# Building the attention stage's block-diagonal v tiles on GpSimd from a dense load, in place of a scattered DMA

## The chip, the cores and the metric

One core of a Trainium2 chip runs the whole program. A core has TensorE (PE: matrix products, with weight loads beside them), VectorE (DVE), ScalarE (ACT), GpSimd (POOL), and SyncE (SP), which here only issues DMAs; ACT issues DMAs too. The engines run their own instruction streams in order and meet at semaphores. The metric is the time of one execution on the device in microseconds: 3269.79 us, the median of 3 runs (3267.46 to 3278.07). Everything is float32.

## The reference

`x` is 8 images of 56 x 56 pixels with 128 channels. Two residual blocks follow each other: `x = x + conv(groupnorm(x))`, with a long convolution done by Fourier transforms, and `x = x + attention(groupnorm(x))`. The change touches only the second, whose core for each token is:

```python
q, k, v = xs @ Wq.T, xs @ Wk.T, 2 * (xs @ Wv.T)       # as 8 heads of 16
q, k, v_h = l2norm(q), l2norm(k), l2norm(v)
attn_head = softmax(einsum('bnhd,bngd->bnhg', v_h, v_h))  # 8 x 8 per token
q = einsum('bnhg,bngd->bnhd', attn_head, q)
k = einsum('bnhg,bngd->bnhd', attn_head, k)
attn = softmax(einsum('bnhd,bnhe->bnde', k, q))           # 16 x 16 per token
out = einsum('bnhd,bnde->bnhe', v, attn)
```

The attention is between the 8 heads of one token, not between tokens. There are 8 x 3136 = 25,088 tokens.

## The kernel before, in words

The program runs stages one after the other: weights, normalisation and projection of the first block, the taps, the convolution (the longest stage), its output projection, then `attend`, then `project_heads`. Only `attend` changes, beside one more constant tile loaded at the start.

**Units and blocks.** `attend` works in 112 units of 224 tokens (`NU`). Two units make a block of 448 tokens (`NB` = 56), the grain at which q, k and v are projected, normalised, and stored to DRAM by the first half of the stage. That half runs 8 units ahead (`AU`) of the second half, which reads the data back in another layout and does the attention.

**The small matrices.** Each token's 8 x 8 and 16 x 16 products are far smaller than TensorE, so tokens are packed block-diagonally. The tile `v_blocks` (`vb`, a ring of 3) is [128, 14, 2, 64]: of its 64 columns in a partition only the 8 of that partition's slot hold values, the rest are zero. The zeros are set once, at the start of the stage, by POOL; after that DMAs write only the slots, 8 values (32 B) at a time. These are 8 DMAs per unit: 4 issued by SP (`turn`, L1117) and 4 by ACT (`turn_half`, L1274).

**PE's order in unit i** (`round_of`): `scores(i)` (L1171, the v times v products), `logits(i-1)` (L1182), the projections of unit i+8 (L1161), `mix(i)` (L1195, the head softmax times q and k), and `outputs(i-1)` (L1206), which reads `v_blocks` again.

**What lies between the products.** ACT takes the exponential of the scores (`exp_s`, L1280), DVE multiplies it by a mask of blocks (`mask`, L1361, writes `e_blocks`), and only then can `mix(i)` run. ACT then takes the exponential of the logits (`exp_l`, L1286), and DVE sums, inverts and multiplies (`divide`, L1378 to L1384, writes `p_norm`), before `outputs(i-1)`. DVE does after that: `weigh(i)` (L1367, L1372), the normalisation of a later block (`normalize_q` at even i: L1345 and L1339; `normalize_kv` at odd i: L1339 and L1354), `leave(i-1)` (L1389), `squares` (L1329), and at odd i `clamp` (L1335), before it comes to `mask(i+1)`. POOL has one large instruction per unit, `spread_k` (L1134), which waits for ACT's `k_mixed`, and at even i a small copy (L1141).

**The other queues.** At even i ACT also stores a block (`store_heads`, L1263 and L1264) and takes square roots (`root`, L1257). The root and the exponential need different activation tables, and so at each change ACT loads one. SP loads `qk_rows` (L1120) and `xn_in` (L1106) for each unit.

The order on every engine is written out by hand; no planner or pool decides it. Three constants of the stage matter: `RING = 3` buffers of `v_blocks`, `qk_rows` and `xn_in`; the wait on `o_ps` that lets a buffer of `v_blocks` be filled again when `outputs` has read it; and the number of `sem_inc` instructions on PE ahead of its loop, 82, which only shifts where the loop's code lies.

Of the kernel before, what the change touches and what calls it, by code (L numbers as in the profile page):

```python
# [67 lines left out]
def load_weights(nc, t, k):  # L68


    with ExitStack() as ctx:
# [954 lines left out]
def attend(nc, t, k):  # L1026
# [21 lines left out]
    with ExitStack() as ctx:
# [30 lines left out]
        in_loaded = [sem(f"in_loaded{m}") for m in range(RING)]  # L1079
        cleared, k_r, qkv_ps, qkv_read = sem("cleared"), sem("k_blocks_ready"), sem("qkv_ps"), sem("qkv_read")  # L1080
# [73 lines left out]
        def _(pe):  # L1154
# [31 lines left out]
            def mix(i, m):  # L1186
# [23 lines left out]
            def round_of(c, j):  # L1210
                i = c * RING + j
                if unit(i):
                    scores(i, j, c + 1)
# [5 lines left out]
                if unit(i):  # L1219
                    mix(i, j)  # L1220
# [4 lines left out]
            for _ in range(82):  # L1225
# [13 lines left out]
        def _(act):  # L1239
# [26 lines left out]
            def turn_half(u):  # L1266
                m, n = u % RING, u // 2
                if u < RING:
                    act.wait_ge(cleared, m + 1)
                else:  # L1270
                    act.wait_ge(o_ps, u - RING + 1)
                act.wait_ge(st_stored[n % 2], 32 * (n // 2 + 1))
                for q in range(4):
                    act.dma_start(v_block(u, 1, q), v_rows(u)[1, q]).then_inc(in_loaded[m], 16)  # L1274

# [28 lines left out]
            for u in range(RING):  # L1304
                turn_half(u)
            for i in range(NU + 1):
                if i >= RING - 1 and unit(i + 1):
                    turn_half(i + 1)
                if unit(i):
                    exp_s(i)  # L1310
                if unit(i - 1):
# [5 lines left out]
                if i % 2 == 0 and i and i // 2 + AHEAD - 2 < NB:  # L1317
                    store_heads(i // 2 + AHEAD - 2)
# [168 lines left out]
def build(nc, t):  # L1487
    scratch(nc, t)
    with ExitStack() as ctx:
# [10 lines left out]
        k.same4, k.same8 = sb("same_of_4", [128, 4]), sb("same_of_8", [128, 64])  # L1500
# [77 lines left out]
```

## Time and profile before

| what | value |
|---|---|
| the profiled execution's own time | 3278.07 us |
| its span on the core | 3276.3 us |
| median of 3 runs | 3269.79 us |
| PE busy | 2894.7 us (88%) |
| DVE busy | 1921.5 us (59%) |
| ACT busy | 1252.0 us (38%) |
| POOL busy | 571.2 us (17%) |

The share of busy time is a mean over stages. By the windows of the trace, `attend` lies between 2020 and about 3145 us of the span, and from 2115 to 3033 us it is in a steady state. "Idle before" in a list of instructions is the time the engine stood still ahead of them, and what follows `<-` is what ended that time. A duration that is longer than another of the same instruction and shape holds a stall inside the instruction. PEclk is the granted clock of TensorE as a part of 2.4 GHz; it takes two values, 1.0 and 0.5.

### The profile page before, as it was taken

The numbers are of one execution on the slowest core, as the hardware profiler recorded it, in microseconds if no ns is written. First come the engines' busy times: TensorE is split into PE (matmuls) and PEld (weight loads), VectorE is DVE, ScalarE is ACT, GpSimd is POOL, SyncE is SP. The second block draws the span as 40 slices with busy tenths as digits, with TensorE's granted clock in tenths as the row PEclk, the third lists the DMA queues.
The fourth block names the chain that finished last, engine by engine and source line by source line (L and its number), as shares of the span: only waits on it lengthen the run. The fifth ranks groups of instructions, "written<-read, shape, count | busy, mean of one in ns | idle before, by whom it ended". The sixth has DMA issues, their size and how long they took to land. (4 is left out here: it accounts for less than half of the span.)

```text
span 3276.3 us, 145314 instructions
## 1 busy us (share of the span) xinstructions
PE 2894.7 (88%) x62769; PEld 2144.3 (65%) x62769; DVE 1921.5 (59%) x3276; ACT 1252.0 (38%) x2841; POOL 571.2 (17%) x473
## 2 busy tenths in 40 slices
PE   5777898999999999999999895688888888888789
PEld 5554268766666666666666342477777777777779
DVE  4453542466666666666666574476666666666533
ACT  3454452422222222222222443455555555555300
POOL 0000020022222222222222122111111111111100
PEclk7778799999999999999999998899999999999889
DMA  5877000012111211211121993455555555555446
GB/s 141 218 232 216 3 2 1 6 45 47 44 44 45 46 44 44 46 45 44 44 47 41 396 401 158 86 85 89 89 86 87 90 87 85 93 87 86 73 127 202
DMA packets 1032899, 315.48 MB, mean 96 GB/s; under 512 B 872434, under 2 KB 1018415, under 8 KB 1028655
## 3 DMA queue, kind: packets, MB, share of 16 engines
q1 hardware_dynamic: 503186, 176.24, 22.4%
q10 hardware_dynamic: 529564, 137.33, 18.5%
q8 instruction: 85, 1.39, 0.2%
q14 instruction: 64, 0.52, 0.0%
HBM read 157.66 MB, written 155.75 MB: 96 GB/s over the span
## 5 line engine op out<-in xcount | busy, mean ns | idle before, releaser
L845 DVE TENSOR_TENSOR terms<-spec,ps_z 112x456 f32<-112x456 f32 x1024 | 575.0, 623 | 404.4 <-PE ps_z L728 404.4
L738 PEld LDWEIGHTS ps_q<-inv_w,prod 112*57 112x57 f32 x16384 | 450.9, 133 | 174.6 <-issue 172.2
L738 PE MATMUL ps_q<-inv_w,prod 112*57 112x56 f32 x16384 | 484.3, 217 | 1.2 <-DVE prod L851 1.2
L826 POOL TENSOR_TENSOR prod<-terms 112x456 f32<-112x456 f32 x256 | 297.7, 1163 | 1000.6 <-DVE terms L845 1000.6
L728 PE MATMUL ps_z<-x_half,fwd_w 120*112 120x456 f32 x1024 | 458.4, 570 | 0.0
L783 ACT ACTIVATE q_half<-ps_q 121x448 f32<-121x448 f32 x255 | 139.2, 546 | 827.1 <-PE ps_y L746 827.1
L1134 POOL TENSOR_TENSOR k_blocks<-k_mixed,same_of 128x896 f32<-128x896 f32 x112 | 188.2, 1680 | 858.9 <-ACT k_mixed L1295 858.9
L1206 PE MATMUL ps_o<-p_norm,v_blocks 128*64 128x64 f32 x6272 | 238.2, 242 | 46.2 <-DVE p_norm L1384 46.1
L1361 DVE TENSOR_TENSOR e_blocks<-s_exp,same_of 128x896 f32<-128x896 f32 x112 | 122.3, 1092 | 240.4 <-ACT s_exp L1280 240.4
L1206 PEld LDWEIGHTS ps_o<-p_norm,v_blocks 128*64 128x64 f32 x6272 | 221.8, 155 | 59.3 <-DVE p_norm L1384 58.7
L728 PEld LDWEIGHTS ps_z<-x_half,fwd_w 120*112 120x112 f32 x1024 | 160.4, 176 | 121.9 <-issue 106.1
L1195 PEld LDWEIGHTS ps_l<-qk_rows,e_blocks 64*64 64x64 f32 x6272 | 108.0, 137 | 178.4 <-issue 178.4
L1171 PE MATMUL ps_s<-v_blocks 128*64 128x64 f32 x6272 | 211.3, 227 | 12.7 <-DMA v_blocks<-v_heads 12.0
L1195 PE MATMUL ps_l<-qk_rows,e_blocks 64*64 64x64 f32 (+1 forms) x6272 | 118.9, 223 | 114.6 <-DVE e_blocks L1361 112.5
L1182 PE MATMUL ps_l<-q_mixed,k_blocks 32*64 32x64 f32 x12544 | 213.9, 219 | 5.7 <-issue 4.6
L1161 PE MATMUL ps_qkv<-weights,xn_in 128*112 128x384 f32 x448 | 180.0, 526 | 36.3 <-issue 24.4
L1171 PEld LDWEIGHTS ps_s<-v_blocks 128*64 128x64 f32 x6272 | 201.2, 143 | 14.2 <-DMA v_blocks<-v_heads 13.2
L1182 PEld LDWEIGHTS ps_l<-q_mixed,k_blocks 32*64 32x64 f32 x12544 | 197.6, 133 | 14.2 <-issue 5.1
L1280 ACT ACTIVATE s_exp<-ps_s 128x896 f32<-128x896 f32 x112 | 102.7, 917 | 263.7 <-issue 226.1
L720 PEld LDWEIGHTS ps_x<-fwd_h,v_in 56*56 56x56 f32 x8192 | 130.0, 128 | 91.9 <-issue 91.8
L720 PE MATMUL ps_x<-fwd_h,v_in 56*56 56x57 f32 x8192 | 163.9, 218 | 4.7 <-DMA v_in<-conv_in 3.9
L851 DVE TENSOR_TENSOR prod<-terms 112x456 f32<-112x456 f32 x256 | 161.9, 632 | 8.8
(135 smaller groups left out, 4276.2 us busy)
## 6 DMA issues: line engine op xcount, KB each, us to landing
qk_heads<-st_qk ACTq DMA_DIRECT2D x56, 476.0 KB, 4.1
qk_rows<-qk_heads SPq DMA_DIRECT2D x112, 238.0 KB
conv_in<-v_sb ACTq DMA_DIRECT2D x112, 224.0 KB, 3.3
v_in<-conv_in SPq DMA_DIRECT2D x512, 49.0 KB
conv_out<-y_sb ACTq DMA_DIRECT2D x512, 49.0 KB
y<-conv_out SPq DMA_DIRECT2D x8, 1792.0 KB, 13.5
x_in<-in_x SPq DMA_DIRECT2D x8, 1568.0 KB, 9.4
shortcut<-short ACTq DMA_DIRECT2D x8, 1568.0 KB, 6.3
```

The costliest lines, as they stand in the source:

```text
L720: last = pe.matmul(ps_x[64 * ri:64 * ri + SIDE, r, c * NF:(c + 1) * NF], v_in[b % 2][rows, c * SIDE:(c + 1) * SIDE], k.fwd_h[rows, ri * NF ...
L728: last = pe.matmul(ps_z[b % 2][x][0:NFFT, 0:PC], k.fwd_w[:, x, :], x_half[b % 2][:].rearrange("p r x -> p (r x)"), start=True, stop=True)
L738: last = pe.matmul(ps_q[64 * ri:64 * ri + NF, c * SIDE:(c + 1) * SIDE], prod[b % 2][:, x, c * NF:(c + 1) * NF], k.inv_w[:, x, ri * SIDE:(r ...
L826: pool.tensor_tensor(prod[b % 2][:, 1, :], terms[b % 2][:, 2, :], terms[b % 2][:, 3, :], ALU.add).then_inc(prod_i_r, 1)
L845: last = dve.tensor_tensor(terms[b % 2][:, x, :], k.spec[0:NFFT, s, bass.ds(c * CC, CC), :].rearrange("p c f -> p (c f)"), ps_z[b % 2][z][ ...
L851: dve.tensor_tensor(prod[b % 2][:, 0, :], terms[b % 2][:, 0, :], terms[b % 2][:, 1, :], ALU.subtract).then_inc(prod_r, 1)
L1134: pool.tensor_tensor(kb[:], bcast(km[i % 2][:], 3, 4), bcast(bcast(k.same4[:], 1, HD), 1, GU), ALU.mult).then_inc(k_r, 1)
L1161: pe.matmul(ps_qkv[j][0:TB, 0:3 * CH], xn[m][:, j * TB:(j + 1) * TB], k.w[:, WQ:WQ + 3, :].rearrange("p a c -> p (a c)"), start=True, stop ...
L1171: last = pe.matmul(to, vb[m][:, g, a, :], vb[m][:, g, a, :], start=True, stop=True)
L1182: last = pe.matmul(ps_l[half:half + 64, s // 2, g * HD:g * HD + 64], kb[rows, g].rearrange("p d m -> p (d m)"), qm[rows, g:g + 4, :], star ...
L1195: last = pe.matmul(ps_l[half:half + 64, g % 2, at:min(at + 64, 512)], eb[rows, g, :], strided(qk[m][rows], g * QKW, [[1, min(64, 512 - at) ...
L1206: last = pe.matmul(ps_o[64 * r:64 * r + 64, g * HD:g * HD + 64], vb[m][:, g, r, :], pn[:, a, g:g + 4, :], start=True, stop=True)
```

## The change

`v` is no longer scattered by DMA into zeroed block tiles. It is loaded densely into a new tile `v_dense` (`vd`, a ring of `NV` = 4, one per block, [128, 56, 8]), by 8 DMAs per block, all on SP. POOL then writes a whole `v_blocks` tile, zeros included, by multiplying the dense tile, read 8 times over, with a mask `slot_of_8` that is 1 in a partition's own slot (`spread_v`, one per unit, 128 x 1792 elements). ACT issues no loads any more. `store_heads` moves on ACT from behind `leave_mix` to between `exp_s` and `exp_l`. The wait for `qk_rows` moves on PE from `scores` to `mix`.

```diff
-        def v_block(u, a, q):
-            at8 = (4 * a + q) * HEADS
-            return vb[u % RING][64 * a + q:64 * a + 64:4, :, :, at8:at8 + HEADS]
...
+            def load_v(n):
+                if n >= NB:
+                    return
+                if n >= NV:
+                    sp.wait_ge(vb_r, 2 * (n - NV) + 2)
+                sp.wait_ge(st_stored[n % 2], 32 * (n // 2 + 1))
+                v = t.VT[n * 2 * UT:(n + 1) * 2 * UT].rearrange("(x a q) (d h) -> a q d x h", q=4, a=2, h=HEADS)
+                for a in range(2):
+                    for q in range(4):
+                        sp.dma_start(vd[n % NV][64 * a + q:64 * a + 64:4], v[a, q]).then_inc(v_loaded[n % NV], 16)
+
+            def load_qk(u):
                 m, n = u % RING, u // 2
                 if u < RING:
-                    sp.wait_ge(cleared, m + 1)
+                    sp.wait_ge(cleared, 1)
                 else:
-                    sp.wait_ge(o_ps, u - RING + 1)
+                    sp.wait_ge(o_r, u - RING + 1)
                 sp.wait_ge(st_stored[n % 2], 32 * (n // 2 + 1))
-                for q in range(4):
-                    sp.dma_start(v_block(u, 0, q), v_rows(u)[0, q]).then_inc(in_loaded[m], 16)
...
             for w in range(AU + 1):
                 load_xn(w)
+            load_v(0)
             for u in range(NU):
-                turn(u)
+                load_qk(u)
                 load_xn(u + AU + 1)
+                if u % 2 == 0:
+                    load_v(u // 2 + 1)
...
+            def spread_v(u):
+                n, g0 = u // 2, u % 2 * 2 * GU
+                if u % 2 == 0:
+                    pool.wait_ge(v_loaded[n % NV], 128 * (n // NV + 1))
+                if u >= RING:
+                    pool.wait_ge(o_ps, u - RING + 1)
+                pool.tensor_tensor(vb[u % RING][:].rearrange("p g r (m h) -> p (g r) m h", h=HEADS),
+                                   bcast(vd[n % NV][:, g0:g0 + 2 * GU], 2, 8),
+                                   bcast(k.slot8[:].rearrange("p (m h) -> p m h", h=HEADS), 1, 2 * GU), ALU.mult).then_inc(vb_r, 1)
...
             for m in range(RING):
-                pool.memset(qk[m][:, GU:, :], 0.0)
-                pool.memset(vb[m][:], 0.0).then_inc(cleared, 1)
+                last = pool.memset(qk[m][:, GU:, :], 0.0)
+            last.then_inc(cleared, 1)
             for n in range(AHEAD - 1):
                 copy_norm(n)
+            spread_v(0)
+            spread_v(1)
             for i in range(NU):
                 spread_k(i)
+                if i + 2 < NU:
+                    spread_v(i + 2)
                 if i % 2 == 0 and i // 2 + AHEAD - 1 < NB:
                     copy_norm(i // 2 + AHEAD - 1)
...
-            def scores(i, m, loads):
-                pe.wait_ge(in_loaded[m], loads * 144)
+            def scores(i, m):
+                pe.wait_ge(vb_r, i + 1)
...
-            def mix(i, m):
+            def mix(i, m, loads):
+                pe.wait_ge(qk_loaded[m], loads * 16)
                 pe.wait_ge(e_r, i + 1)
...
-            for _ in range(82):
+            for _ in range(80):
                 pe.sem_inc(aligned, 1)
...
             for i in range(NU + 1):
-                if i >= RING - 1 and unit(i + 1):
-                    turn_half(i + 1)
                 if unit(i):
                     exp_s(i)
+                if i % 2 == 0 and i and i // 2 + AHEAD - 2 < NB:
+                    store_heads(i // 2 + AHEAD - 2)
                 if unit(i - 1):
                     exp_l(i - 1)
                 if unit(i + AU):
                     copy_in(2 * (i + AU))
                 if unit(i):
                     leave_mix(i)
-                if i % 2 == 0 and i and i // 2 + AHEAD - 2 < NB:
-                    store_heads(i // 2 + AHEAD - 2)
...
+    c["c_slot8"] = np.repeat((4 * (p // 64) + p % 4)[:, None] == np.arange(8), HEADS, axis=1)
```

What stands on the queues, in the middle of the stage. POOL, before: `spread_k` twice, and the copy of an even unit.

```order
L1134 TENSOR_TENSOR k_blocks<-k_mixed,same_of 128x896 [waits l_ps,k_mixed_ready] x2
L1141 COPY st_qk<-nrm 112x32 [waits st_stored0,nrm_ready]
L1134 TENSOR_TENSOR k_blocks<-k_mixed,same_of 128x896 [waits l_ps,k_mixed_ready] x2
L1141 COPY st_qk<-nrm 112x32 [waits st_stored1,nrm_ready]
L1134 TENSOR_TENSOR k_blocks<-k_mixed,same_of 128x896 [waits l_ps,k_mixed_ready] x2
```

POOL, now (the line numbers are those of the changed kernel; `v_blocks` is written by `spread_v`, and its wait on `o_ps` is for `outputs` of the unit before):

```order
L1139 TENSOR_TENSOR k_blocks<-k_mixed,same_of 128x896 [waits l_ps,k_mixed_ready]
L1154 TENSOR_TENSOR v_blocks<-v_dense,slot_of 128x1792 [waits o_ps,v_dense_loaded3]
L1146 COPY st_qk<-nrm 112x32 [waits st_stored1,nrm_ready]
L1139 TENSOR_TENSOR k_blocks<-k_mixed,same_of 128x896 [waits l_ps,k_mixed_ready]
L1154 TENSOR_TENSOR v_blocks<-v_dense,slot_of 128x1792 [waits o_ps]
```

Behind every `k_blocks` there is now a `v_blocks` of twice its elements, and the small copy comes behind that.

ACT, before, from the loads of one even unit to its root:

```order
L1274 DMA v_blocks<-v_heads 16x28x8 [waits st_stored1,o_ps]
L1274 DMA v_blocks<-v_heads 16x28x8 x3
L1280 ACTIVATE s_exp<-ps_s 128x896 [waits e_ready,s_ps]
L1286 ACTIVATE p_exp<-ps_l 128x448 [waits p_ready,l_ps]
L1248 ACTIVATE sq<-ps_qkv 112x256 [waits st_ready,nsq_ready,qkv_ps]
L1249 ACTIVATE sq<-ps_qkv 112x16x8
L1250 ACTIVATE qkv<-ps_qkv 112x384
L1294 ACTIVATE d_sq<-ps_l 128x14 [waits k_blocks_ready,q_mixed_ready,mix_ps]
L1295 ACTIVATE k_mixed<-ps_l 128x224
L1263 DMA v_heads<-st_v 112x4x128 [waits v_norm_ready,st_ready]
L1264 DMA qk_heads<-st_qk 112x4x272
L1257 ACT_TABLE_LOAD [waits rnorm_ready,v_norm_ready]
```

ACT, now:

```order
L1290 ACTIVATE s_exp<-ps_s 128x896 [waits e_ready,s_ps]
L1283 DMA v_heads<-st_v 112x4x128 [waits v_norm_ready,st_ready]
L1284 DMA qk_heads<-st_qk 112x4x272
L1296 ACTIVATE p_exp<-ps_l 128x448 [waits p_ready,l_ps]
L1268 ACTIVATE sq<-ps_qkv 112x256 [waits st_ready,nsq_ready,qkv_ps]
L1269 ACTIVATE sq<-ps_qkv 112x16x8
L1270 ACTIVATE qkv<-ps_qkv 112x384
L1304 ACTIVATE d_sq<-ps_l 128x14 [waits k_blocks_ready,q_mixed_ready,mix_ps]
L1305 ACTIVATE k_mixed<-ps_l 128x224
L1277 ACT_TABLE_LOAD [waits rnorm_ready,v_norm_ready]
```

The four loads ahead of `s_exp` are gone, and the store of a block, with its wait for DVE's `st_ready`, now stands ahead of `p_exp`.

## Rows read from the trace of the kernel before

**Rows 1.** Windows: us; busy us (x instructions) of PE, PEld, DVE, ACT, POOL; clock; DMA.

```profile
2115.19:3032.77 917.58, 786.31 (x27555) 675.53 (x27552) 621.34 (x1019) 483.08 (x1112) 174.72 (x146) 0.97 0.56 88
2504.39:2514.29 9.90, 7.82 (x290) 6.67 (x288) 6.94 (x11) 6.21 (x16) 1.92 (x3) 1.00 0.56 92
2514.29:2522.84 8.55, 7.83 (x290) 6.68 (x288) 5.85 (x11) 3.73 (x8) 1.68 (x2) 1.00 0.60 89
```

**Rows 2.** Waits between 2200 and 2900 us: total us, times, longest.

```profile
POOL k_blocks L1134 <- ACT k_mixed L1295: 542.9, 73, 8.6
...
PE ps_l L1195 <- DVE e_blocks L1361: 68.4, 63, 2.0
...
PE ps_o L1206 <- DVE p_norm L1384: 31.1, 73, 0.5
```

**Rows 3.** Timeline of two units: start, length, engine, line, what [idle before].

```profile
2504.39 1.85 PE L1171 MATMUL ps_s<-v_blocks 128*64 128x64 f32 x56
...
2505.27 0.53 ACT L1250 ACTIVATE qkv<-ps_qkv 112x384 f32<-112x384 f32 x1
2505.28 2.30 ACTq L1274 DMA_DIRECT2D v_blocks<-v_heads  x3
2505.82 0.69 DVE L1339 TENSOR_TENSOR st_qk<-qkv,rnorm 112x512 f32<-112x512 f32 x1
...
2506.81 0.93 DVE L1329 TENSOR_REDUCE nsq<-sq 112x48 f32<-112x768 f32 x1
...
2507.67 1.28 ACT L1280 ACT_TABLE_LOAD   x1 [1.87 <-issue]
...
2508.96 0.92 ACT L1280 ACTIVATE s_exp<-ps_s 128x896 f32<-128x896 f32 x1
...
2509.91 1.09 DVE L1361 TENSOR_TENSOR e_blocks<-s_exp,same_of 128x896 f32<-128x896 f32 x1 [2.17 <-ACT s_exp L1280]
...
2511.15 1.03 PE L1195 MATMUL ps_l<-qk_rows,e_blocks 64*64 64x64 f32 x56 [1.65 <-DVE e_blocks L1361]
...
2512.74 1.68 POOL L1134 TENSOR_TENSOR k_blocks<-k_mixed,same_of 128x896 f32<-128x896 f32 x1 [7.51 <-ACT k_mixed L1295]
...
2513.06 1.91 DVE L1339 TENSOR_TENSOR st_qk<-qkv,rnorm 112x512 f32<-112x512 f32 x1
...
2514.89 0.68 DVE L1354 TENSOR_TENSOR st_v<-qkv,rnorm 112x512 f32<-112x512 f32 x1
...
2516.85 0.21 DVE L1335 TENSOR_SCALAR nsq_c<-nsq 112x96 f32<-112x96 f32 x1
...
2517.87 1.54 PE L1161 MATMUL ps_qkv<-weights,xn_in 128*112 128x384 f32 x4
...
2518.46 1.09 DVE L1361 TENSOR_TENSOR e_blocks<-s_exp,same_of 128x896 f32<-128x896 f32 x1 [1.41 <-ACT s_exp L1280]
```

**Rows 4.** Timeline of PE: `outputs` of two units, the second in a stretch of low clock.

```profile
2215.48 1.85 PE L1206 MATMUL ps_o<-p_norm,v_blocks 128*64 128x64 f32 x56 [0.43 <-DVE p_norm L1384]
...
2225.37 3.25 PE L1206 MATMUL ps_o<-p_norm,v_blocks 128*64 128x64 f32 x56 [0.43 <-DVE p_norm L1384]
```

**Rows 5.** Window of the second one's stretch; columns as in Rows 1.

```profile
2225.13:2228.54 3.41, 3.17 (x60) 3.17 (x62) 3.15 (x5) 1.17 (x5) 1.68 (x1) 0.50 0.00 0
```

**Rows 6.** One line, L1339 (`st_qk`): duration ns min/median/max, starts, shape.

```profile
L1339 DVE TENSOR_TENSOR st_qk<-qkv,rnorm x112: 683/694/1912, 2046.0 to 3084.1; 112x512 f32<-112x512 f32 x112
```

**Rows 7.** The same view for L967, a product in the stage before.

```profile
L967 DVE TENSOR_TENSOR z<-u,y x56: 1072/1092/1721, 1818.7 to 2001.8; 128x896 f32<-128x896 f32 x56
```

**Rows 8.** Groups on POOL by shape: busy us, mean ns | idle before.

```profile
L826 POOL TENSOR_TENSOR prod<-terms 112x456 f32<-112x456 f32 x256 | 297.7, 1163 | 1000.6 <-DVE terms L845 1000.6
L1134 POOL TENSOR_TENSOR k_blocks<-k_mixed,same_of 128x896 f32<-128x896 f32 x112 | 188.2, 1680 | 858.9 <-ACT k_mixed L1295 858.9
...
L457 POOL TENSOR_TENSOR features<-features,last_rinv 111x2048 f32<-111x2048 f32 x7 | 25.2, 3608 | 473.6 <-DVE last_rinv L636 473.6
```

**Rows 9.** The page's costliest groups: the scores on PE.

```profile
L1171 PE MATMUL ps_s<-v_blocks 128*64 128x64 f32 x6272 | 211.3, 227 | 12.7 <-DMA v_blocks<-v_heads 12.0
```

More of the change, by code:

```diff
@@ L1044, in attend @@
     RING = 3
+    NV = 4
     LOOPED = (NU - AU) // RING
@@ L1063, in attend @@
         vb = [sb(f"v_blocks{m}", [128, GU, 2, 64]) for m in range(RING)]
+        vd = [sb(f"v_dense{m}", [128, 4 * GU, HEADS]) for m in range(NV)]
         qk = [sb(f"qk_rows{m}", [128, GU + 1, QKW]) for m in range(RING)]
@@ L1078, in attend @@
         st_stored = [sem(f"st_stored{m}") for m in range(2)]
-        in_loaded = [sem(f"in_loaded{m}") for m in range(RING)]
-        cleared, k_r, qkv_ps, qkv_read = sem("cleared"), sem("k_blocks_ready"), sem("qkv_ps"), sem("qkv_read")
+        v_loaded = [sem(f"v_dense_loaded{m}") for m in range(NV)]
+        qk_loaded = [sem(f"qk_loaded{m}") for m in range(RING)]
+        cleared, vb_r, k_r, qkv_ps, qkv_read = sem("cleared"), sem("v_blocks_ready"), sem("k_blocks_ready"), sem("qkv_ps"), sem("qkv_read")
         nsq_r, nsc_r, nrm_r, rn_r, st_r, vn_r = (sem(n) for n in ("nsq_ready", "nsq_clamped", "nrm_ready", "rnorm_ready", "st_ready", "v_norm_ready"))
@@ L1106, in load_xn @@
                 sp.dma_start(xn[w % RING][:], t.XN[b, :, c * UT:(c + 1) * UT]).then_inc(xn_loaded[w % RING], 16)
-            def turn(u):
-                at = slice(u * UT, (u + 1) * UT)
+            def load_v(n):
[9 more added lines that the diff above has]
+            def load_qk(u):
                 m, n = u % RING, u // 2
                 if u < RING:
-                    sp.wait_ge(cleared, m + 1)
+                    sp.wait_ge(cleared, 1)
                 else:
-                    sp.wait_ge(o_ps, u - RING + 1)
+                    sp.wait_ge(o_r, u - RING + 1)
                 sp.wait_ge(st_stored[n % 2], 32 * (n // 2 + 1))
-                for q in range(4):
-                    sp.dma_start(v_block(u, 0, q), v_rows(u)[0, q]).then_inc(in_loaded[m], 16)
-                if u >= RING:
-                    sp.wait_ge(o_r, u - RING + 1)
-                sp.dma_start(qk[m][:, 0:GU, :], t.QK[at].rearrange("(g n) h x -> (n h) g x", n=16)).then_inc(in_loaded[m], 16)
+                sp.dma_start(qk[m][:, 0:GU, :], t.QK[u * UT:(u + 1) * UT].rearrange("(g n) h x -> (n h) g x", n=16)).then_inc(qk_loaded[m], 16)
             for w in range(AU + 1):
                 load_xn(w)
+            load_v(0)
             for u in range(NU):
-                turn(u)
+                load_qk(u)
                 load_xn(u + AU + 1)
+                if u % 2 == 0:
+                    load_v(u // 2 + 1)
         @block.gpsimd
@@ L1212, in round_of @@
                 if unit(i):
-                    scores(i, j, c + 1)
+                    scores(i, j)
                 if unit(i - 1):
@@ L1219, in round_of @@
                 if unit(i):
-                    mix(i, j)
+                    mix(i, j, c + 1)
                 if unit(i - 1):
                     outputs(i - 1, (j - 1) % RING)
-            for _ in range(82):
+            for _ in range(80):
                 pe.sem_inc(aligned, 1)
@@ L1264, in store_heads @@
                 act.dma_start(t.QK[at].rearrange("(j p) h x -> p j (h x)", p=TB), st_qk[n % 2][:].rearrange("p j h x -> p j (h x)")).then_inc(st_stored[n % 2], 16)
[L1266 to L1274, printed above, removed]
             def exp_s(i):
@@ L1303, in _ @@
                         store_heads(bk // BPB - 1)
-            for u in range(RING):
-                turn_half(u)
             for i in range(NU + 1):
-                if i >= RING - 1 and unit(i + 1):
-                    turn_half(i + 1)
                 if unit(i):
                     exp_s(i)
+                if i % 2 == 0 and i and i // 2 + AHEAD - 2 < NB:
+                    store_heads(i // 2 + AHEAD - 2)
                 if unit(i - 1):
@@ L1499, in build @@
         k.dc = sb("zero_freq", [1, NFFT])
-        k.same4, k.same8 = sb("same_of_4", [128, 4]), sb("same_of_8", [128, 64])
+        k.same4, k.same8, k.slot8 = sb("same_of_4", [128, 4]), sb("same_of_8", [128, 64]), sb("slot_of_8", [128, 64])
         k.fwd_h, k.fwd_w = sb("fwd_h", [64 + SIDE, 2 * NF]), sb("fwd_w", [120, 2, NFFT])
@@ L1547, in tables @@
     c["c_same8"] = np.tile(np.kron(np.eye(8), np.ones((HEADS, HEADS))), (2, 1))
+    p = np.arange(128)
+    c["c_slot8"] = np.repeat((4 * (p // 64) + p % 4)[:, None] == np.arange(8), HEADS, axis=1)
     q, p = np.meshgrid(np.arange(NFFT), np.arange(TAPS), indexing="ij")
```

4 lines of the change are left out of this document (1 added, 3 removed).

## The prediction

> **What bounds the kernel now.** Read the windows first. The steady state of `attend` is 97 units in 917.58 us [rows 1], 9.46 us a unit, 18.92 a pair. Two neighbours last 9.90 and 8.55 us, 18.45 a pair, and PE is busy for 7.8 us in each [rows 1]. So PE is the fullest engine, but it loses about 2 us in one unit and 0.7 in the other. I call them the long and the short unit, and T the start of the unit's scores: 2504.39 and 2514.29 [rows 3].
>
> The waits say where the loss is: PE ahead of `mix`, for `e_blocks`, 68.4 us in 700, and ahead of `outputs`, for `p_norm`, 31.1 us [rows 2]. The timeline says why. In the long unit ACT issues loads until 2507.58, loads a table until 2508.95, and only then takes the exponential of scores that PE ended at 2506.24; the mask starts at 2509.91, T + 5.52, and PE waits 1.65 us [rows 3]. In the short unit the mask starts at 2518.46, T + 4.17. From the mask's start to the next unit's scores it is 4.38 us in both (2509.91 to 2514.29; 2518.46 to 2514.29 + 8.55) [rows 1, 3]: mask, sum, inverse, product, outputs, one after the other. **When the mask can start sets the unit.**
>
> The 18.92 against 18.45 is the clock. Where it is granted at half, 1.2 GHz, for 3.4 us [rows 5], `outputs` took 3.25 us [rows 4] where it takes 1.85 at the full clock [rows 4]. That is 1.40 us, so 0.47 a pair is one such drop in three pairs. The one shown came behind a long unit's mix.
>
> **What POOL and DVE do to each other.** This decides the case. `st_qk` on DVE takes 0.69 us in the long unit. In the short one it starts at 2513.06, while POOL's `k_blocks` runs (2512.74 to 2514.42), and takes 1.91: it ends at 2514.97, 0.55 us behind POOL's end [rows 3]. Over the kernel its median is 694 ns and its maximum 1912 [rows 6]. So DVE stood until POOL was done and had only its start-up, 0.14 us, behind it. `z`, another product of two SBUF tiles, goes from 1092 to 1721 ns at most [rows 7]. Products of two SBUF tiles on DVE in `attend` are the mask, `p_norm`, `st_qk` and `st_v`. The Trainium skill (SBUF — State Buffer, Who interferes with whom) states this as a lock: a DVE instruction with two SBUF inputs and a GpSimd instruction that reads SBUF exclude each other, and the first one keeps the port for its whole length. The 1912 ns agree with the half of it that this trace shows; that POOL waits for DVE in turn, no row here shows.
>
> **The change, part by part.**
>
> *ACT's loads go.* Four issues a unit; three of them take 2505.28 to 2507.58 in the long unit [rows 3], so 0.77 each and about 3 us of ACT's queue. Were nothing else changed, the table load could start when the copy ends, 2505.80 [rows 3], and the mask at 2505.80 + 1.28 + 0.92 + 0.05 = 2508.05, T + 3.66. In the short unit it could start at T + 1.85 + 0.92 + 0.05, T + 2.8. What is late next is PE itself: scores, logits and projections end at 2519.41, T + 5.12 [rows 3]. This is worth up to 1.9 us in the long unit and 0.55 in the short.
>
> *POOL's spread comes.* 1792 elements with two dense inputs. Nearest rows [rows 8]: `k_blocks`, 896 elements, 1680 ns, and `features`, 2048 in 3608, lie on one line, 180 ns + 1.674 per element, but in both one input is a single value repeated along the inner dimension. `prod` has two dense inputs, like the new one: (1163 - 180) / 456 = 2.156 per element. So 180 + 1792 x 2.156 = 4.04 us by `prod`, 3.18 by the other two; in plain proportion to `prod` it would be 4.57. I take 4.04. POOL then has 1.68 + 4.04 = 5.7 us of work and its small copy in 9.46: it is no bound by itself, and its 542.9 us of waiting in 700 [rows 2] is room. The Trainium skill (GPSIMD Engine Reference, Performance versus the Vector engine) gives 2.6 cycles per element for two inputs at 1.2 GHz; 2.156 ns agrees, and the 1.674 of a repeated operand is faster than that.
>
> *Where it lies.* It waits for `outputs(i-1)`, so it starts when PE starts the scores: at T + 0.1. It thus lies on DVE's normalisation and the next mask.
>
> Long unit: POOL T + 0.10 to 4.14. `st_qk`, which came at 2505.82 = T + 1.43, waits and ends 0.55 behind POOL. From its start to the end of the `nsq` reduction is 1.92 us (2505.82 to 2507.74) [rows 3], less 0.14 of start-up done while it waited, plus 0.04: the mask starts 1.82 behind POOL, T + 5.96. Unit: 5.96 + 4.38 = 10.34. The mask came at 5.52 before, so ACT's freed 3 us buy nothing, and 0.44 is added.
>
> Short unit: `k_blocks` ends at T + 0.13, `st_qk` runs behind it to T + 0.68. POOL is waiting by then and `st_v` has not begun; I take it that POOL gets the port: T + 0.68 to 4.72. Then `st_v`, `leave`, `nsq`, `clamp`, from 2514.89 to 2517.06, 2.17 - 0.14 + 0.04 = 2.07, and the mask at T + 6.79 where it was at 4.17. Unit: 11.17 against 8.55.
>
> Pair: 21.5 against 18.45.
>
> *The clock.* PE's wait ahead of mix grows from 1.65 to 2.1 us and from about 0.3 to 2.9 (the mask's start plus the 1.24 from 2509.91 to 2511.15, less 5.12), so drops will be more frequent. A drop ahead of a short unit costs 1.40 but moves T, and so the spread, behind `st_v` (which then ends at T - 0.1): POOL to T + 4.14, the mask as if at T + 4.0, the unit 8.4 instead of 11.2. Net -1.4. Ahead of a long unit it moves T to where `st_qk` slips in first, and the cost and the gain cancel. With the first kind in one pair of five the pair is 21.2. With it in every pair it is 20.1.
>
> *The rest.* The store ahead of `exp_l` waits for `st_v`: short unit, T + 5.3, plus 0.8 of issue and 0.5 of exponential, 6.6; the sum of `p_exp` is not due before the mask's end, T + 7.9. Hidden; if the mask were early, this would be late next. SP: 8 issues a pair as before, some 6 us of 18.9 at ACT's 0.77 each, and v is asked for two units before POOL wants it, so a wait on a store there holds only `qk_rows`, now needed 5 us later, at mix. The number and size of the packets stay: 32 B. `scores` needs a tile that POOL finished at T + 4.7 of the unit before: 6 us of room. `spread_k` is wanted at T + 8 or later, POOL is free by T + 4.8. At the start PE waited 12.0 us for the first v, loaded by ACT [rows 9]; SP can now load it earlier, and two spreads in a row, 8.1 us, take the place of that wait. I count 0, with 5 either way. The new constant, the loop's shift by two instructions: 0.
>
> **The sum.** 56 pairs x (21.2 - 18.92) = +128 us. The profiled execution took 3278.07 around its span of 3276.3, so 3406; it was the slowest of the three, 8 above their median of 3269.79, and against that I say **3400 us**.
>
> **The rivals.**
>
> *A: DVE keeps the port for st_v.* The instructions follow each other within 0.1 us on DVE, and nothing here shows who is served when both wait. Then POOL runs T + 1.28 to 5.32 in the short unit; the mask ends 0.95 behind it, as if started at 5.18: 9.56. Pair 19.9, with the drops of before (0.47) 20.4: +1.4 x 56 = +80, 3350.
>
> *B: the spread takes 3.18 us.* Both units lose 0.86 of the forecast: 9.48 + 10.31 = 19.8, with drops 20.1: +66, 3336. For it: two rows of the multiplication lie on that line, and `prod` is an addition. Against: the dense inputs.
>
> *C: A and B together.* Long 9.48, short 3.18 + 1.28 = 4.46, mask as if at 4.32, 8.70: 18.2, drops at most as now: -28 to -40, 3236 to 3242. The net sign turns where the spread's length falls below about 3.4 us with DVE served first.
>
> *D: no blocking by the spread.* What the change removes would then be all there is: PE goes from projections to mix at T + 5.12 and the next T comes at about 8.0 in both (long: 3.66 + 4.38 = 8.04). Pair 16.05, no drops: -2.87 x 56 = -161, 3109. It is decided by one thing: whether `st_qk` still takes 1.9 us and more when POOL runs. Against it stand rows 6 and 7.
>
> **Chances.** Forecast 0.46, A 0.17, B 0.17, C 0.07, D 0.09, something worse (a spread of 4.57 us: 1.06 a pair more, 3460) 0.04. About 0.3% is what a measurement of this kernel can tell from no change. C and D make faster 0.15, with a little of C and A near zero 0.04 for the same, slower 0.81. The range takes in A, B and the 4.57: 3290 to 3465. The forecast's own, from 20.1 to 21.5 a pair and 5 us at the start: 3330 to 3420.
>
> **What would show it.** Right: `v_blocks` on POOL near 4.0 us; `st_qk` in long units near 3.2 us (1.43 to 4.14, and 0.55); `st_v` near 4.6 in short ones; the mask starting 1.8 to 2.1 behind POOL's end; PE's wait for `e_blocks` above 2 us in most units, and more stretches at half clock. ACT's exponential then ends well before the mask begins, and the mask's releaser is no longer ACT. Wrong: `st_qk` and `st_v` near 0.69 under a running spread (D); a mask of 3 us with a normal `st_v` (A); a spread of 3.2 (B); a wait of `scores` for `v_blocks`, or of POOL for `v_dense`, which I price at nothing.

## The result, and the profile after

| | before | after |
|---|---|---|
| median | 3269.41 us | 3363.39 us (4 runs, 3359.36 to 3365.20) |
| span of the profiled run | 3276.3 us | 3360.9 us |
| DVE busy | 1921.5 us | 2212.1 us |
| POOL busy | 571.2 us | 1068.1 us |
| mean granted clock of PE | 0.941 | 0.928 |

The changed kernel takes 1.028 times as long, with a 95% interval of 1.026 to 1.030: 94 us more, where 130 was forecast. The two spans differ by 84.6 us, and the steady state holds it: the first scores come 5.6 us earlier (2069.2 for 2074.8), and from them to the end of the last outputs it is 1167.3 us for 1075.6, 91.7 more. The ratios below leave out one execution in a slower state, 3256.84 us in experiment 3.

Windows of the kernel after, columns as in [rows 1]: 94 units, then two neighbours, then two others.

```profile
2135.08:3110.84 975.76, 798.63 (x26702) 690.59 (x26698) 849.12 (x988) 481.33 (x1081) 593.54 (x236) 0.92 0.50 80
2508.18:2520.10 11.92, 9.19 (x290) 8.02 (x288) 10.45 (x13) 5.33 (x13) 5.96 (x3) 0.86 0.45 96
2520.10:2528.75 8.65, 7.77 (x290) 6.62 (x288) 7.56 (x10) 4.91 (x11) 6.73 (x3) 1.00 0.53 59
2341.64:2353.34 11.70, 9.17 (x290) 8.06 (x287) 9.83 (x12) 4.62 (x11) 5.97 (x3) 0.85 0.50 99
2353.34:2363.72 10.38, 7.83 (x291) 6.68 (x288) 10.17 (x11) 5.63 (x13) 6.23 (x3) 1.00 0.31 41
```

A unit takes 975.76 / 94 = 10.38 us, a pair 20.76, against 18.92. The pair is still uneven, but the other way round. The unit that was the short one (k and v normalised in it) takes 11.92 here, at a mean clock of 0.86, and the other one 8.65 at full clock. I keep the prediction's names, so "short" is now the longer. Each of the 47 short units in this window holds a stretch of half clock (a "drop"), where before 18 of 47 pairs had one, in their long unit.

Page of the kernel after, the groups that answer to [rows 8] and to `st_v` and the mask: busy us, mean ns | idle before.

```profile
L1154 POOL TENSOR_TENSOR v_blocks<-v_dense,slot_of 128x1792 f32<-128x1792 f32 x112 | 461.2, 4118 | 88.7 <-PE ps_o L1226 80.3
...
L1139 POOL TENSOR_TENSOR k_blocks<-k_mixed,same_of 128x896 f32<-128x896 f32 x112 | 188.3, 1681 | 380.8 <-ACT k_mixed L1305 380.8
...
L1367 DVE TENSOR_TENSOR e_blocks<-s_exp,same_of 128x896 f32<-128x896 f32 x112 | 190.3, 1699 | 71.3 <-ACT s_exp L1290 71.3
L1360 DVE TENSOR_TENSOR st_v<-qkv,rnorm 112x512 f32<-112x512 f32 x56 | 231.3, 4131 | 0.0
```

The spread takes 4118 ns and is the second thing POOL does; `st_v`, 680 ns when free, takes 4131 on average; the mask 1699 for 1092 before. Those 3.45 us on 56 `st_v` are 193 us of DVE standing, most of the 291 us by which its busy time grew. Timeline of one pair, columns as in [rows 3]:

```profile
2499.92 4.01 POOL L1154 TENSOR_TENSOR v_blocks<-v_dense,slot_of 128x1792 f32<-128x1792 f32 x1 [1.26 <-PE ps_o L1226]
...
2502.39 2.49 DVE L1367 TENSOR_TENSOR e_blocks<-s_exp,same_of 128x896 f32<-128x896 f32 x1 [1.06 <-ACT s_exp L1290]
...
2503.87 1.11 POOL L1146 COPY st_qk<-nrm 112x32 f32<-112x32 f32 x1
...
2506.57 1.68 POOL L1139 TENSOR_TENSOR k_blocks<-k_mixed,same_of 128x896 f32<-128x896 f32 x1 [1.59 <-ACT k_mixed L1305]
...
2506.93 1.87 DVE L1345 TENSOR_TENSOR st_qk<-qkv,rnorm 112x512 f32<-112x512 f32 x1
...
2508.18 1.85 PE L1190 MATMUL ps_s<-v_blocks 128*64 128x64 f32 x56
2508.44 4.20 POOL L1154 TENSOR_TENSOR v_blocks<-v_dense,slot_of 128x1792 f32<-128x1792 f32 x1 [0.18 <-PE ps_o L1226]
2508.72 4.47 DVE L1360 TENSOR_TENSOR st_v<-qkv,rnorm 112x512 f32<-112x512 f32 x1
...
2514.58 1.08 DVE L1367 TENSOR_TENSOR e_blocks<-s_exp,same_of 128x896 f32<-128x896 f32 x1
...
2515.77 1.24 PE L1215 MATMUL ps_l<-qk_rows,e_blocks 64*64 64x64 f32 x56 [2.47 <-DVE e_blocks L1367]
...
2517.27 3.00 PE L1226 MATMUL ps_o<-p_norm,v_blocks 128*64 128x64 f32 x56 [0.26 <-DVE p_norm L1390]
...
2519.97 0.69 DVE L1345 TENSOR_TENSOR st_qk<-qkv,rnorm 112x512 f32<-112x512 f32 x1
...
2520.10 1.80 PE L1190 MATMUL ps_s<-v_blocks 128*64 128x64 f32 x56
2520.43 4.09 POOL L1154 TENSOR_TENSOR v_blocks<-v_dense,slot_of 128x1792 f32<-128x1792 f32 x1 [1.19 <-PE ps_o L1226]
```

Read it by engine. *Short unit, from 2508.18.* `k_blocks` ends at 2508.25 and `st_qk`, which stood behind it, at 2508.80. The spread is issued at 2508.44 and ends at 2512.64. `st_v` is asked for at 2508.72 and ends at 2513.19, 0.55 behind the spread. The mask comes at 2514.58, T + 6.40, and PE, which ended the projections at T + 5.12, has waited 2.47 us for it. The outputs then fall into half clock, 3.00 us. *Long unit, from 2520.10 (and its twin before, where it begins at 2499.6).* `st_qk` starts at 2519.97, ahead of T, and so ahead of the spread: it takes 0.69. The mask is asked for at 2502.39 and ends at 2504.88, 0.95 behind the spread's end (2503.93). PE's projections end at 2504.65, so PE loses 0.33 us, no more.

Waits of the kernel after, 2200 to 2900 us, to be read beside [rows 2]:

```profile
ACT p_exp L1296 <- DVE st_v L1360: 106.4, 33, 3.3
...
PE ps_l L1215 <- DVE e_blocks L1367: 85.3, 34, 2.6
POOL v_blocks L1154 <- PE ps_o L1226: 49.4, 68, 1.7
```

PE's wait for the mask is 85.3 us in 34 times, one in each short unit, up to 2.6 us. `p_exp` waits 106.4 us for `st_v`: that is the moved store. The sum of `p_exp` stands behind the mask on DVE, which comes later still. In this window POOL's spread waits for `outputs`, never for its loads.

### The profile page after: what moved, and what is told of

It reads as the page before. It is cut to its first block and busy times, and to the rows that moved or that the text cites. A ratio compares the mean times of both kernels' runs of the same rounds, so it can differ in the third digit from the quotient of the medians.

```text
span 3360.9 us, 145079 instructions
## 1 busy us (share of the span) xinstructions
PE 2928.1 (87%) x62769; PEld 2176.7 (65%) x62769; DVE 2212.1 (66%) x3276; ACT 1265.6 (38%) x2841; POOL 1068.1 (32%) x582
## 5 line engine op out<-in xcount | busy, mean ns | idle before, releaser
L1154 POOL TENSOR_TENSOR v_blocks<-v_dense,slot_of 128x1792 f32<-128x1792 f32 x112 | 461.2, 4118 | 88.7 <-PE ps_o L1226 80.3
L1226 PE MATMUL ps_o<-p_norm,v_blocks 128*64 128x64 f32 x6272 | 272.1, 262 | 49.0 <-DVE p_norm L1390 46.7
L1226 PEld LDWEIGHTS ps_o<-p_norm,v_blocks 128*64 128x64 f32 x6272 | 255.1, 174 | 62.9 <-DVE p_norm L1390 60.2
L1367 DVE TENSOR_TENSOR e_blocks<-s_exp,same_of 128x896 f32<-128x896 f32 x112 | 190.3, 1699 | 71.3 <-ACT s_exp L1290 71.3
L1360 DVE TENSOR_TENSOR st_v<-qkv,rnorm 112x512 f32<-112x512 f32 x56 | 231.3, 4131 | 0.0
```

What stands on the lines that cost most here:

```text
L1154: pool.tensor_tensor(vb[u % RING][:].rearrange("p g r (m h) -> p (g r) m h", h=HEADS), bcast(vd[n % NV][:, g0:g0 + 2 * GU], 2, 8), bcast(k ...
L1226: last = pe.matmul(ps_o[64 * r:64 * r + 64, g * HD:g * HD + 64], vb[m][:, g, r, :], pn[:, a, g:g + 4, :], start=True, stop=True)
L1360: dve.tensor_tensor(st_v[a][:].rearrange("p j (d h) -> p j d h", h=HEADS), qkv[a][:, :, 2 * CH:].rearrange("p j (d h) -> p j d h", h=HEADS ...
L1367: dve.tensor_tensor(eb[:], ex[:], bcast(k.same8[:], 1, GU), ALU.mult).then_inc(e_r, 1)
```

## The experiments

Each is run against the kernel before on its own chip (medians of 3272.0 to 3273.3 us). "Changed" is the kernel after, 3363 us. It was not run again beside the experiments, and the kernel before took 3269.4 us then; so a difference to it is uncertain by some 4 us.

**1. The product's second operand in PSUM.**

```diff
+        ps_k = psum("ps_k")
+        same8 = ps_k[:, 0:64]
+        rn = [ps_k[0:TB, 64 + 96 * m:160 + 96 * m] ... for m in range(2)]
+        zi = [ps_k[:, 256 + 28 * m:284 + 28 * m] ... for m in range(2)]
```

> The changed kernel, with one operand of each of DVE's four products of two SBUF tiles (the mask, rnorm for st_qk and st_v, z_inv for p_norm) held in PSUM. POOL's work stays as it is. Port theory (the time was lost because these products and POOL's spread exclude each other): a pair falls from 20.8 to between 16.1 and 17 us, 3364 - 56 x (20.8 - 16.5) = about 3120 us, st_qk and st_v near 0.7 us under a running spread. Rival, POOL's time or the dense load on one queue is what costs: no change, 3340 to 3370 us.

Measured: 3153.49 us, 0.963 of before (0.961 to 0.965), 33 above the 3120 expected; the pair, 16.6 us, lies in the range expected. The spread is as long as ever, 4002 ns in the median. `st_v` takes 678 to 682 ns. Most of what the changed kernel lost is gone with the exclusion, and ACT's freed time appears. Timeline of DVE and POOL in one short unit:

```profile
2510.08 1.68 POOL L1144 TENSOR_TENSOR k_blocks<-k_mixed,same_of 128x896 f32<-128x896 f32 x1 [2.14 <-ACT k_mixed L1310]
...
2510.99 0.68 DVE L1365 TENSOR_TENSOR st_v<-qkv,ps_k 112x512 f32<-112x512 f32 x1
...
2511.72 3.99 POOL L1159 TENSOR_TENSOR v_blocks<-v_dense,slot_of 128x1792 f32<-128x1792 f32 x1
...
2512.95 2.83 DVE L1346 TENSOR_SCALAR nsq_c<-nsq 112x96 f32<-112x96 f32 x1
...
2515.70 1.07 DVE L1372 TENSOR_TENSOR e_blocks<-s_exp,ps_k 128x896 f32<-128x896 f32 x1
```

`st_v` now runs under `k_blocks`. But the clamp, a `tensor_scalar` with one SBUF input, stands to 2515.78, 0.07 behind the spread's end at 2515.71, and the mask behind it. Units of 8.95 and 7.66 us.

**2. POOL as full, but reading nothing.**

```diff
-                pool.tensor_tensor(vb[...], bcast(vd[...]), bcast(k.slot8[...]), ALU.mult)
+                pool.memset(vb[u % RING][:], 0.0)   # 1.59 us
+                pool.memset(vb[u % RING][:], 0.0)   # 1.59 us
+                pool.memset(vb[u % RING][:, 0:6], 0.0)   # 0.74 us
```

> The changed kernel with the spread replaced by three memsets of the same total length, 1.59 + 1.59 + 0.7 us, which write and read nothing; v_blocks is then zero, so the attention's numbers are not computed from v. Port theory, reads only: as psum_all, about 3120 us. Theory that POOL's occupation delays k_blocks or v_blocks for PE: 3340 to 3370 us, since POOL is as full. Theory that POOL's writes block DVE too: st_v near 2 us or more.

Measured: 3099.63 us, 0.947 (0.945 to 0.949). This kernel leaves `v` out of `v_blocks`: the tile is zero. The products and the clamp over the whole kernel (ns min/median/max), then one clamp beside the memsets:

```profile
L1363 DVE TENSOR_TENSOR st_v<-qkv,rnorm x56: 677/679/685, 2042.5 to 2911.9; 112x512 f32<-112x512 f32 x56
...
L1344 DVE TENSOR_SCALAR nsq_c<-nsq x56: 209/834/1214, 2035.1 to 2895.0; 112x96 f32<-112x96 f32 x56
...
2514.44 1.59 POOL L1157 MEMSET v_blocks<- 128x1792 f32 x1
2515.25 0.84 DVE L1344 TENSOR_SCALAR nsq_c<-nsq 112x96 f32<-112x96 f32 x1
```

With 3.9 us of writes on POOL in the same place, `st_v` stays at 677 to 685 ns and the mask at 1082 to 1095: the writes hold up none of the products. They do hold up the clamp, a `tensor_scalar` with one SBUF input (`nsq_c`): it takes 834 ns in the median for 210, and ends at 2516.09, 0.06 behind the memset's end at 2516.03. That costs no time here: the units take 7.66 and 8.00 us, as in experiment 5. So neither POOL's occupation nor its writes made the changed kernel slow; its reads did.

**3. The removal from ACT alone, on the kernel before.**

```diff
-                for q in range(4):
-                    sp.dma_start(v_block(u, 0, q), ...)
+                for a in range(2):
+                    for q in range(4):
+                        sp.dma_start(v_block(u, a, q), ...)
...
-                    turn_half(i + 1)
```

> The kernel before with ACT's four scattered loads issued by SP, behind SP's four: the removal from ACT alone, without the spread. By the prediction's rival D: mask at T + 3.7 in long units and pairs near 16.1 to 17 us, 3110 to 3160 us, if SP keeps up. SP then has 8 x 0.65 + 0.66 + 1.4 = 7.3 us of issues in a unit, starting when outputs end; if the last load lands behind the next scores' turn, PE waits for v_blocks and a unit is 9 to 10 us: 3240 to 3330 us. Theory that ACT's loads were hidden: 3270 us.

Measured: 3209.78 us (3198 to 3257), 0.980 (0.976 to 0.984), between the two ranges expected. It is faster than the kernel before, though the interval leaves open whether by 2%. So ACT's issues were worth something, but the eight loads on SP are late. Its waits, 2200 to 2900 us:

```profile
PE ps_s L1172 <- DMA qk_rows<-qk_heads: 57.0, 72, 1.6
DVE e_blocks L1358 <- ACT s_exp L1281: 56.0, 79, 1.7
```

PE waits for its scores up to 1.6 us, 72 times in 79 units (`qk_rows`, issued behind the eight loads, carries the same semaphore). The 161 us given for rival D need these loads out of PE's way as well; experiments 2 and 5 reach it, 172 and 170 us below the kernel before.

**4. The store where it was.**

```diff
                 if unit(i):
                     exp_s(i)
-                if i % 2 == 0 and i and ...: store_heads(...)
...
                     leave_mix(i)
+                if i % 2 == 0 and i and ...: store_heads(...)
```

> The changed kernel with the block's store back behind leave_mix. Port theory: the store adds 0.8 us ahead of the table load and the root, so st_qk comes 0.8 us later and in more long units behind the spread instead of ahead of it: long units of 10.3 instead of 8.8 us where that happens, 3364 to 3440 us. Rival, ACT's wait for st_v ahead of p_exp is what costs: faster, 3300 us or less.

Measured: 3400.60 us, 37 above the changed kernel. The long units take 9.92 us on average instead of 8.80, the short ones 11.54 instead of 11.96. The root starts 1.89 us behind the end of `k_mixed`, and 1.31 in the changed kernel: moving the store brings it 0.6 us forward, not the 0.8 expected. With the store back, `st_qk` comes ahead of the spread in 19 of 47 long units (8.95 us on average); in the changed kernel it does in 43 of 47. The prediction priced the move at nothing.

**5. The clamp's input in PSUM too.**

```diff
+        nsq = [ps_k[0:TB, 312 + 96 * m:408 + 96 * m] ... for m in range(2)]
```

> psum_all with one tile more in PSUM: nsq, the input of the clamp. In psum_all 53 of 56 clamps (tensor_scalar, one SBUF input, 210 ns when free) took about 2.8 us and ended 0.07 us behind the spread, and the mask of that unit stood behind them: 8.95 us a unit against 7.66. Theory, the clamp is blocked by the spread as the products were: 56 x 1.2 = 65 us less than psum_all, 3080 to 3095 us, clamps at 0.2 us. Rival, the clamp is slow for another reason (a write to SBUF is what collides): unchanged, 3145 to 3160 us.

Measured: 3102.16 us, 0.948 (0.946 to 0.949), 51 below experiment 1 and 7 above the range expected. The clamp, the products and the spread in this run, each over the whole kernel (ns min/median/max):

```profile
L1347 DVE TENSOR_SCALAR nsq_c<-ps_k x56: 257/258/259, 2037.1 to 2896.9; 112x96 f32<-112x96 f32 x56
...
L1373 DVE TENSOR_TENSOR e_blocks<-s_exp,ps_k x112: 1086/1089/1090, 2069.8 to 2962.6; 128x896 f32<-128x896 f32 x112
...
L1160 POOL TENSOR_TENSOR v_blocks<-v_dense,slot_of x112: 3961/4000/4022, 2061.6 to 2951.3; 128x1792 f32<-128x1792 f32 x112
```

The clamp takes 258 ns, always. Units take 7.66 and 8.00 us, and PE is busy for 683.8 of the 700 us from 2200 to 2900: it is the limit now. No stretch at half clock is left in the steady state. This is the best version with the full output: 5% faster than the kernel before, 8% than the changed one.

**6. Only rnorm in PSUM.**

> The changed kernel with only rnorm in PSUM: st_qk and st_v are free of the spread, the mask and p_norm are not. Port theory: short units as in psum_all, since there the clamp waited to the spread's end anyway and the mask runs behind it (8.95 us); long units with the mask at the spread's end, 8.5 to 8.8 us in place of 7.66: a pair of about 17.6, 3364 - 56 x 3.2 = 3185 us. If most of the loss sat in the mask itself and not in st_v: 3300 us or more.

Measured: 3182.01 us, 0.972 (0.970 to 0.974). Freeing `st_qk` and `st_v` alone takes back 181 of the 261 us between the changed kernel and experiment 5. Both units take 8.6 us: the mask ends 0.95 us behind the spread in each.

**7. The spread in four pieces.**

```diff
-                pool.tensor_tensor(vb[...] (28 columns of slots), ...)
+                for x in range(4):
+                    last = pool.tensor_tensor(vb[...][:, 7 * x:7 * x + 7], ...)
```

> The changed kernel with the spread cut into four instructions of 448 elements, each about 0.18 + 448 x 2.12 ns = 1.1 us. Nothing moves to PSUM. Port theory with first come, first served: a DVE product waits for one piece and not for 4 us, so st_v ends about 1.1 us after it is asked for, the mask likewise: a pair of 17.5 to 18.5 us, 3180 to 3240 us. If POOL keeps the port across its own instructions: as the changed kernel, 3364 us, or above it by the three extra starts.

Measured: 3167.05 us, 0.968 (0.966 to 0.970); the pair of 17.0 us is below the range expected. Its products and pieces:

```profile
L1363 DVE TENSOR_TENSOR st_v<-qkv,rnorm x56: 682/1627/1640, 2045.2 to 2981.0; 112x512 f32<-112x512 f32 x56
...
L1156 POOL TENSOR_TENSOR v_blocks<-v_dense,slot_of x448: 1117/1387/2119, 2062.1 to 3020.5; 128x448 f32<-128x448 f32 x150
```

`st_v` waits for one piece (1.64 us at most, 0.68 free). A piece, 1.12 us when free, waits for a product in its turn (up to 2.12). So the engines alternate: POOL does not keep the port across its own instructions.

**8. Three unread products on PE in the short units.**

```diff
+                for x in range(3):
+                    pe.matmul(ps_j[0:TB, 0:384], k.w[...], k.w[...])
...
-            with pe.Fori(1, LOOPED) as c:            # 3 rounds
+            with pe.Fori(1, LOOPED // 2) as c:       # 6 rounds
```

> The changed kernel with three products of 384 columns that nobody reads, 2.3 us, on PE ahead of mix in the short units only, where PE waited 2.5 us; PE's loop is 6 rounds long instead of 3 so that even units are known. The stretches at half clock go. By the prediction (the cost of a drop and what it gives back cancel ahead of a long unit): short units 10.8, long units 10.3 to 10.4, a pair of 21.1, 3340 to 3390 us. If the drops are a cost of their own: 56 x 1.2 less, about 3295 us.

Measured: 3575.59 us. It told nothing of the clock: PE stood ahead of its scores for 72 us in 700 on nothing but issue, up to 4 us at a time, which no run with a loop of three rounds does.

**9. The six rounds alone.**

> The changed kernel with six rounds instead of three in PE's loop and nothing else, the form that the run with three unread products had. If the longer loop is what made that run 3576 us: stops of PE ahead of scores and logits that end on nothing but issue, 3450 to 3580 us. If the three products did it: 3364 us.

Measured: 3515.26 us (one run). The same stops; its waits, 2200 to 2900 us:

```profile
PE ps_s L1190 <- issue: 61.6, 34, 5.6
```

The longer loop spoils the run, and experiment 8 is void. What in the loop's length does it was not looked into.

**10. One unread product in every unit, three rounds.**

```diff
+            def junk():
+                pe.matmul(ps_j[0:TB, :], k.w[:, 0, 0:TB], k.w[:, 0:4, :]...)
```

> The changed kernel with one product of 512 columns that nobody reads, 1.03 us, ahead of mix in every unit; PE's loop stays 3 rounds. It lies in waits of PE (2.5 us in short units; 0.3 ahead of mix and 0.5 ahead of outputs in long ones, so 0.2 us is added there). If it keeps the clock up: short units 10.8, long 10.4, a pair of 21.2 against 20.76, 3364 + 25 = 3390 us, because a drop on the outputs ahead of a long unit gives back more than it costs. If a drop is a plain cost: 3364 - 56 x 1.1 = 3300 us.

Measured: 3389.85 us, 26 above the changed kernel, as expected for a product that keeps the clock up. Drops fell from 47 to 30 in 47 pairs. But the units do not bear out that account. The 17 pairs without a drop take 10.81 and 10.41 us, 21.22 together; the 30 with one take 12.26 and 8.97, 21.23 together, where a pair of the changed kernel, always with a drop, takes 20.76. So the pairs with a drop are longer than the changed kernel's too, and the run gives no price for a drop by itself. What it does show is this: in all 17 pairs without a drop `st_qk` comes behind the spread, and in 28 of the 30 with one ahead of it.

**11. The addition alone, on the kernel before.**

```diff
+            def idle_spread(u):
+                pool.wait_ge(o_ps, u - RING + 1)
+                pool.tensor_tensor(idle[:], k.w[:, 0:GU, :], k.w[:, 1:GU + 1, :], ALU.mult)
```

> The kernel before, its ACT loads and all else kept, plus one POOL product per unit as long as the spread (two dense inputs of 1792 elements, into a tile that nobody reads), behind spread_k and with the same wait on o_ps. The addition alone. Port theory: long units 10.3 us where st_qk comes behind POOL's start, short ones 11 to 12, a pair of 21 to 21.5 in place of 18.95: 3272 + 56 x 2.3 = 3400 us. Rival, the loss in the changed kernel comes from its dense load or from scores waiting for v_blocks: 3270 us.

Measured: 3422.63 us, 1.045 (1.043 to 1.048), 23 above the 3400 expected. `st_v` in this run:

```profile
L1364 DVE TENSOR_TENSOR st_v<-qkv,rnorm x56: 677/4470/4485, 2045.0 to 3236.4; 112x512 f32<-112x512 f32 x56
```

Nothing was taken away, and nothing depends on the tile written: +149 us come from a product of POOL that reads SBUF at that time. Long units take 10.36 us, short ones 11.61.

**12. PSUM operands alone, on the kernel before.**

> The kernel before with the mask's constant, rnorm and z_inv in PSUM. st_qk no longer waits for k_blocks (1.36 us in the short units), but the mask there waits for ACT, not for DVE: 3272 us within 10. If PSUM operands are faster by themselves, so that psum_all gained for another reason than the port: 3200 us or less.

Measured: 3275.45 us, 1.000 (0.999 to 1.002). In the kernel before, the 1.36 us that `st_qk` stands behind `k_blocks` are free of charge, and PSUM operands gain nothing by themselves (`st_qk` takes 687 ns in the median and 691 at most).

## Why the prediction was right, and where not

**What bounds the kernel: right.** The mask sets the unit. From its end to the next scores it is 3.30 us in the long unit (2504.88 to 2508.18), 3.29 before (2511.00 to 2514.29). In the short unit it is 4.44 (2515.66 to 2520.10), as the outputs run at half clock there.

**The spread's length: right.** 4.04 was taken from `prod`; 4.00 is a spread that waits for nothing (experiment 5). That makes (4000 - 180) / 1792 = 2.13 ns per element, `prod`'s pace, so two dense inputs, not the kind of arithmetic, set it, and rival B falls. The Trainium skill (GPSIMD Engine Reference, Performance versus the Vector engine) gives 2.6 cycles per element for two inputs, at 1.2 GHz an estimate of 2.17 ns; the 2.13 agrees.

**The exclusion: right, in both directions.** `st_v` takes 4469 ns in the median and ends 0.55 us behind the spread. That POOL waits for DVE in turn no row before showed: POOL's small copy, 243 ns when free, takes 1.11 us behind the mask (2503.87), and the spread is 4.20 us where it meets the end of `st_qk` (2508.44). Rival A falls by the same timeline, `st_v` being asked for 0.28 us after the spread. Rival D's mechanism is what experiments 1 and 5 build. The Trainium skill's rule (SBUF — State Buffer, Who interferes with whom) holds in both halves.

**The short unit: right within 0.4 us.** 11.17 was forecast without a drop; 10.93 is found in the changed kernel's one such unit near its steady state (2113.71, below), 10.8 in experiment 10. In the timeline the spread ends at T + 4.46 for 4.72, since `k_blocks` ends at T + 0.07, and the mask comes 1.94 behind it for 2.07.

**The drops: more of them, as forecast, but their place and their worth were wrong.** This is the step that failed. It had the drops ahead of a long unit cancel, and those ahead of a short unit give back 1.4 us in one pair of five, 0.28 a pair. Found in the steady state was a drop ahead of every long unit and none ahead of a short one, and it gives back more than it costs. The changed kernel shows this without any edit. Windows of two units that begin just ahead of the steady state, then POOL and DVE at the start of two long units:

```profile
2113.71:2124.64 10.93, 8.09 (x290) 6.80 (x288) 9.61 (x12) 4.38 (x10) 5.87 (x3) 1.00 0.69 119
2124.64:2135.08 10.44, 7.82 (x291) 6.67 (x287) 10.23 (x11) 5.86 (x14) 6.39 (x4) 1.00 0.32 45
...
2124.97 4.00 POOL L1154 TENSOR_TENSOR v_blocks<-v_dense,slot_of 128x1792 f32<-128x1792 f32 x1 [0.22 <-PE ps_o L1226]
2125.48 4.05 DVE L1345 TENSOR_TENSOR st_qk<-qkv,rnorm 112x512 f32<-112x512 f32 x1
...
2353.66 3.98 POOL L1154 TENSOR_TENSOR v_blocks<-v_dense,slot_of 128x1792 f32<-128x1792 f32 x1 [0.44 <-PE ps_o L1226]
2353.94 4.25 DVE L1345 TENSOR_TENSOR st_qk<-qkv,rnorm 112x512 f32<-112x512 f32 x1
```

- *No drop (2113.71).* `st_qk` is asked for 0.51 us behind the spread and takes 4.05: 10.93 + 10.44 = 21.37.
- *A drop that comes early (2341.64).* The low clock takes `mix` too (1.74 us), on which ACT's root and with it `st_qk` hang. `st_qk` is asked for 0.28 us behind the spread and takes 4.25: 11.70 + 10.38 = 22.08. Four of the 47 pairs are so.
- *A drop on the outputs alone (2508.18).* It moves T and not `st_qk`, which slips in ahead of the spread: 11.92 + 8.65 = 20.57. In this way 43 of the 47 pairs run.

Over the 47 pairs the mean is 11.96 + 8.80 = 20.76, so against the pair without a drop, a drop costs 1.0 us in the short unit and saves 1.6 in the next: 0.6 a pair, where 0 was booked. That price rests on one pair at full clock. The forecast of 10.34 for a long unit with `st_qk` behind the spread was met by 10.38 and 10.44. Unit by unit the forecast is further off than the pair: 10.34 for a long one and 11.17 for a short one without a drop, 8.80 and 11.96 measured. Of its signs, `st_qk` near 3.2 us in long units (0.69 in 43 of 47) and a wait of PE above 2 us in most units (34 of 68) did not come. That the pair of 21.2 lies only 0.4 above the 20.76 is in part luck: 0.28 was taken off for a drop that never fell, and 0.6 came off by one that was priced at nothing.

**The store: the missing term.** "Hidden" was true of its wait for `st_v`, and the other end was not priced: where it stood before, it kept ACT from the root by 0.6 us. Experiment 4 measures the move at 37 us. Neither the move nor the drop is enough by itself. With the store moved and no drop, `st_qk` came behind the spread in the pair at 2113.71 and in all 17 such pairs of experiment 10; with the store back, in 28 of 47 pairs, most of them with a drop. The 37 us and the 0.6 us a pair are thus two views of one event, `st_qk` ahead of the spread, and must not be added. Forecast +128 and -37 make +91, against +94 measured; that is no more than the right size.

**What was priced at nothing and was nothing:** the dense load (`v_dense` lands 3.8 us after its issue, and but for its very first spread, 8.3 us, POOL waits for `outputs`, not for it), the scores' wait for `v_blocks`, the wait for `qk_rows` at mix. The start gained 5.6 us where 0 with 5 either way was given.

**Not seen ahead:** the clamp. It was listed in the short unit's chain as work that runs freely. In the changed kernel it met a spread only twice (2.9 and 3.1 us); once `st_v` was freed, it met one in 53 of 56.

## What to carry to other kernels

Before work is moved to GpSimd, list what VectorE does in that stretch of time and mark each product of two SBUF tiles, and each `tensor_scalar` that reads and writes SBUF: the engines then take turns, whole instruction by whole instruction, and it is the wait of the first one on the path that counts, not the busy share (POOL was 17% busy). The cure need not be to move the work back: small operands of VectorE in PSUM removed the exclusion, and cutting the long instruction in four took most of it away. And where two engines race for the same port every round, a delay can pay: here a slower TensorE and an earlier table load together moved a 0.7 us instruction ahead of a 4 us one.

## What the runs showed of the hardware that was not expected

- A VectorE `tensor_scalar` with a single SBUF input (112 x 96, float32, SBUF to SBUF) is blocked by a GpSimd product: 210 ns free, 2826 in the median when it meets one (experiment 1), ending 0.07 us behind it. With its input in PSUM it takes 258 ns and is never blocked. The Trainium skill (SBUF — State Buffer, Who interferes with whom) counts `tensor_scalar` among the instructions that can take the shared ports; these 2826 ns agree. `tensor_reduce` ran freely under the spread (about 920 ns).
- GpSimd memsets delay none of VectorE's products of two SBUF tiles (`st_v` 677 to 685 ns), but they do block the `tensor_scalar`: 834 ns in the median for 210 (experiment 2).
- A PSUM operand costs little: the mask takes 1089 ns in the median for 1092, `st_v` 680 for 678, the clamp 258 for 210.
- PE's loop with six rounds instead of three: 3515 us for 3363, with stops of up to 5.6 us that end on issue alone.
